# A graph attention and feed-forward kernel: a new instruction order on every engine, and an end without a common barrier

## The chip, the cores and the metric

The kernel runs on the 8 cores of one Trainium2 chip; every core runs the same program on its own slice of the data, and no core waits for another. The metric is device microseconds of the slowest core. Each core has five instruction streams that run side by side and meet only at semaphores: TensorE (PE, matmuls), VectorE (DVE), ScalarE (ACT), GpSimd (POOL) and SyncE (SP, which only issues DMAs here).

## What is computed

A two-layer, eight-head graph attention over 4 graphs of 512 nodes, added to `x`, and then a two-layer feed-forward whose weights are quantised to -1, 0, 1 and whose activations are quantised per row. Cut to what matters:

```python
def gat_layer(x, adj, W, a_self, a_neigh, b):
    feat = jnp.einsum('nf,hfo->hno', x, W)
    e = leaky_relu(attn_self[:, :, None] + attn_neigh[:, None, :], 0.2) + MASK_VAL * (1.0 - adj)[None]
    out = jnp.einsum('hnm,hmo->hno', jax.nn.softmax(e, -1), feat) + b[:, None, :]
    return jax.nn.elu(concat_heads(out))

def act_quant(x):                      # per row
    scale = 127.0 / jnp.clip(jnp.max(jnp.abs(x), -1, keepdims=True), 1e-5)
    return jnp.clip(jnp.round(x * scale), -128, 127) / scale
def weight_quant(w):                   # one scale for the whole matrix
    scale = 1.0 / jnp.clip(jnp.mean(jnp.abs(w)), 1e-5)
    return jnp.clip(jnp.round(w * scale), -1, 1) / scale

x = x + vmap(per_graph)(ctx_512, layernorm(x))              # adj is the normalised x, MASK_VAL -1e10
h = jax.nn.silu(act_quant(layernorm(x)) @ weight_quant(W1).T)   # 512 -> 2048
x = x + act_quant(h) @ weight_quant(W2).T                       # 2048 -> 512
```

With a mask of -1e10 times a continuous number, each row of the softmax picks one node, unless two entries of the row are very close. The kernel computes that case (`one_neighbour`) and beside it a small number, the verdict, that says whether this was allowed; where it was not, the general path (`general_attention`, `feed_forward`) computes everything again. With these inputs the general path is jumped over.

## The kernel before

A core owns 256 of 512 rows, as two tiles t = 0 and 1 of 128 rows. All loads are issued on SP in one fixed order: x, the context, the attention weights, then the two feed-forward matrices, each 4 MB in 9 loads. Weight matrix i (0 or 1) passes through these steps, cut into 8 pieces of 128x1024 (16 half pieces for the sums):

- **sums** of absolute values, on ACT or DVE as the table `SUMS` says, each as soon as its load has landed; `weight_total(i)` on PE adds over partitions, and `weight_scale(i)` on DVE makes the scale (L987 to L990);
- **rounding** of each piece to int16 with that scale, on ACT, POOL or DVE as the table `ROUND` says (L839, L640, L995);
- **clip(i, f)** on DVE (L1004), two pieces at a time, to bf16 numbers -1, 0, 1. Only then can a matmul read them.

The rows pass through: `two_hops`, `turn_ctx`, `gat_first`, `gat_second(t)` on PE (L686, L696, L704, L713) with exponentials on ACT and the rest of the ELU on DVE; `add_attention` and `norm_x` on DVE; `turn_x(t)` on PE (L739), copied to SBUF by ACT (`copy_xT`, L859); `hidden(t, f)` on PE (L750, four matmuls each); `silus` on ACT (L868); `hidden_max`, `scale_h`, `round_h` on DVE (L1008 to L1020); `turn_h(t)` on PE (L757); `copy_hT`, three on ACT (L874) and one on DVE; `project` on PE (L770, 32 matmuls); `result(t)` on DVE (L1036); the stores, t = 0 from SP, t = 1 from ACT (L924).

The proof rides along: POOL squares the rows of x (`graph_squares`), then all of w1 (`w1_squares`, L608, the tree L577 and L610); `proof_rows` on PE (L722 to L724) waits for these and stands in PE's queue ahead of `weight_total(0)`. `spread_factors` on POOL (L620 to L628) makes the verdict, and stands in POOL's queue ahead of the first rounding. `keep_clock(n)` is n matmuls on zeros (L664) that nobody reads; they only keep PE busy.

The order on each engine is the order in which the code is written. At the end, SP and ACT wait for their stores, all five engines meet at the barrier that closes the block (L545), each loads the verdict into a register (L1121) and jumps over the general path (bacc.py:44).

Of the kernel before, what the change touches and what calls it, by code (L numbers as in the profile page):

```python
# [4 lines left out]
FP32 = mybir.dt.float32  # L5
# [404 lines left out]
def one_neighbour(nc, A, wq, wdeq, ident, ident16, verdict, sb, pb, sem):  # L410
# [53 lines left out]
    junk = sb("squares_junk", [P, D], FP32)  # L464
    sq = hid[:, 1].rearrange("p (t n) -> p t n", t=RT)
    norms = sb("norms", [P, 8], FP32)
    ctx_row = sb("ctx_norm_row", [1, 1], FP32)
    ctx_ss = sb("ctx_sumsq", [P, 1], FP32)
    rt0 = sb("norm_row", [1, 8], FP32)
# [15 lines left out]
    ps_total = [bank[2], bank[1]]  # L485
# [9 lines left out]
    NORMS = N_W1 + KD  # L495
# [14 lines left out]
    def each(name, n=OT):  # L510
# [11 lines left out]
    pick_mm, pick_ready, hop_mm, hop_dve, hop_act = (one(n) for n in ("pick_mm", "pick", "hop_mm", "hop_dve", "hop_act"))  # L522
# [5 lines left out]
    hq, hTt, hqT_act, hqT_dve = one("hq"), each("hTt"), each("hqT_act"), each("hqT_dve")  # L528
    f2, outr, stored = (each(n) for n in ("f2_", "outr", "stored"))
    act_norms, pool_norms, v_in, v_mm, v_set, row_set, factors_set = (one(n) for n in (  # L530
        "act_norms", "pool_norms", "v_in", "v_mm", "v_set", "row_set", "factors"))
    spread_sq, spread_set, verdict_ready = (one(n) for n in ("spread_sq", "spread", "verdict"))
# [12 lines left out]
    with nc.Block() as block:  # L545
        @block.sync
        def _(sp):
            def load(i, n):
                at, width = FF_LOADS[n]
                stretch = A[("ff1", "ff2")[i]][P * at:P * (at + width)].rearrange("(p c) -> p c", p=P)  # L550
                sp.dma_start(raw[i][:, at:at + width], stretch).then_inc(ff_in[i][n], 16)

            for t in range(RT):
                sp.dma_start(X[:, t, :], A["x"][t * P:(t + 1) * P]).then_inc(x_in[t], 16)  # L554
            sp.dma_start(ctxp[:], A["ctxp"]).then_inc(ctx_in, 16)
            sp.dma_start(w0[:], A["w0"]).then_inc(w0_in, 16)
            for n in range(3):
                load(0, n)
# [626 lines left out]
```

## Time and profile before

| | |
|---|---|
| time, median of 3 runs | 86.92 us (86.47 to 87.21) |
| time of the profiled execution | 86.87 us |
| span of its slowest core (core 1), first to last instruction | 85.1 us |
| spans of the 8 cores | 83.9 to 85.1 us |
| mean granted TensorE clock of the cores | 0.815 to 0.865 of full speed |
| busy: PE, DVE, POOL, ACT | 55.7, 48.6, 38.7, 37.2 us |
| end of the second `result` on DVE | 77.73 us |

No engine is busy for more than 65% of the span, and the loads end before the middle of it. So the time is in the order of things: the reader has to look for the places where an engine stands still, and ask who releases it. The profile's chain of waits, followed back from the end, puts 14% of the span down to an engine that waited for nothing that the profile shows.

### The profile page before, as it was taken

What the parts mean: (1) busy time and instruction counts of PE and PEld (TensorE: products, weight loads), DVE (VectorE), ACT (ScalarE), POOL (GpSimd) and SP (SyncE); (2) the same over time, 40 slices, a digit from 0 to 9 for tenths busy, and PEclk for the clock granted to TensorE, in tenths of its full rate; (3) what the DMA queues carried; (4) which work ended last, traced back from release to release, by engine and by line L of the source; (5) the groups of instructions that cost most, each with busy time, mean ns of one, the idle gap of its engine ahead of it and who ended that gap; (6) DMA issues with size and microseconds to landing.
All of it is one profiled execution on the core that took longest, in us unless ns stands there. A gap on an engine that the chain in (4) does not pass through costs nothing.

```text
span 85.1 us, 796 instructions; the slowest of 8 cores (83.9 to 85.1 us)
## 1 busy us (share of the span) xinstructions
PE 55.7 (65%) x222; PEld 27.4 (32%) x222; DVE 48.6 (57%) x83; ACT 37.2 (44%) x60; POOL 38.7 (46%) x65
## 2 busy tenths in 40 slices
PE   2997299999999100299914289994029999991000
PEld 1354177663443000154401133441028363340000
DVE  3333635407719995038049964999999599624000
ACT  4263633149649950000920099999305849000000
POOL 5600999978889998538896003000002920000000
PEclk9999655799999997556999555899755699999955
DMA  0959999999999999971000000000000000003200
GB/s 7 257 120 297 277 331 320 335 329 312 331 319 321 327 324 339 334 262 53 0 0 0 0 0 4 4 0 0 0 0 0 0 0 0 8 0 137 110 15 8
DMA packets 4332, 11.66 MB, mean 137 GB/s; under 512 B 481, under 2 KB 481, under 8 KB 4322
## 3 DMA queue, kind: packets, MB, share of 16 engines
q1 hardware_dynamic: 4176, 11.28, 42.9%
q10 hardware_dynamic: 146, 0.27, 0.8%
q8 instruction: 3, 0.05, 0.3%
q14 instruction: 7, 0.06, 0.2%
HBM read 11.02 MB, written 0.52 MB: 136 GB/s over the span
## 4 chain that ended last, share of the span: by engine, by line
PE 36%; DVE 20%; issue 14%; DMA 7%; POOL 7%; ACT 5%; SPq 2%; DVEq 0%; ACTq 0%
PE bank_pair L770 9%; PE bank_pair L713 8%; DMA x_graph<-in_x 7%; DVE w_sums L945 5%; PE bank_pair L686 4%; DVE h_block_max L1008 4%; PE bank_pair L664 4%; PE bank_pair L696 3%; PE bank_pair L757 3%; ACT w1q L839 2%; DVE w1q L1004 2%; SPq L554 2%; DVE x_centred L969 1%; POOL x_rstd L634 1%; POOL w1q L640 1%
## 5 line engine op out<-in xcount | busy, mean ns | idle before, releaser
L664 PE MATMUL bank_pair<-clock_fill 128*128 128x512 bf16 x42 | 14.4, 500 | 1.6 <-DVE clock_fill L1053 1.6
L577 POOL TENSOR_TENSOR hidden<-hidden 128x1024 f32<-128x1024 f32 (+8 forms) x18 | 12.7, 704 | 1.4
L750 PE MATMUL bank_pair<-w1q,xqT 128*128 128x512 bf16 x32 | 9.4, 460 | 2.9 <-DVE w1q L1004 2.9
L945 DVE TENSOR_REDUCE w_sums<-ff_raw 128x1 f32<-128x1024 f32 (+1 forms) x8 | 9.2, 1145 | 2.1 <-DMA ff_raw<-in_ff 2.1
L640 POOL TENSOR_SCALAR w2q<-ff_raw,w_scale 128x1024 int16<-128x1024 f32 x2 | 3.2, 1591 | 12.5 <-DVE w_scale L990 12.5
L664 PEld LDWEIGHTS bank_pair<-clock_fill 128*128 128x128 bf16 x42 | 5.0, 126 | 7.8 <-issue 3.9
L859 ACT ACTIVATE xqT<-bank_pair 128x512 bf16<-128x512 f16 x2 | 1.2, 597 | 14.4 <-PE bank_pair L739 14.4
L770 PE MATMUL bank_pair<-w2q,hqT 128*128 128x512 bf16 x32 | 7.4, 379 | 0.0
L713 PE MATMUL bank_pair<-w,hT 128*128 128x512 f32 x16 | 7.1, 597 | 0.1
L750 PEld LDWEIGHTS bank_pair<-w1q,xqT 128*128 128x128 bf16 x32 | 3.5, 113 | 8.6 <-issue 6.6
L1004 DVE TENSOR_SCALAR w1q<-w1q 128x2048 bf16<-128x2048 int16 x4 | 3.6, 900 | 4.5 <-POOL w1q L640 3.4
L583 POOL TENSOR_TENSOR hidden<-x_graph 128x2048 f32<-128x2048 f32 x1 | 3.6, 3599 | 5.0 <-DMA x_graph<-in_x 5.0
L874 ACT ACTIVATE hqT<-bank_pair 128x1024 bf16<-128x1024 f16 x3 | 3.0, 1022 | 6.0 <-PE bank_pair L757 6.0
L934 DVE MAX8 top<-x_graph 128x8 f32<-128x512 f32 x4 | 2.7, 695 | 5.0 <-DMA x_graph<-in_x 5.0
L722 PE MATMUL bank_pair<-norms,ones 128*1 128x7 f32 x2 | 0.2, 172 | 7.7 <-issue 7.7
L832 ACT ACTIVATE w1q<-ff_raw 128x1024 bf16<-128x1024 f32 (+1 forms) x5 | 4.8, 962 | 0.7 <-DMA ff_raw<-in_ff 0.7
L686 PE MATMUL bank_pair<-pickT,other_than_largest 128*128 128x256 bf16 x16 | 3.6, 419 | 2.1 <-ACT other_than_largest L821 2.1
L1008 DVE TENSOR_REDUCE h_block_max<-hidden 128x1 f32<-128x1024 f32 x4 | 4.8, 1208 | 0.0
L821 ACT ACTIVATE other_than_largest<-x_graph,top 128x512 bf16<-128x512 f32 x4 | 2.8, 721 | 4.5 <-DVE top L934 4.5
L868 ACT ACTIVATE hidden<-bank_pair,x_dequant 128x1024 f32<-128x1024 f32 x4 | 4.4, 1104 | 0.0
L839 ACT ACTIVATE w1q<-ff_raw,w_scale 128x1024 int16<-128x1024 f32 x4 | 4.4, 1138 | 0.0
L713 PEld LDWEIGHTS bank_pair<-w,hT 128*128 128x128 f32 x16 | 3.0, 190 | 4.3 <-issue 4.3
(108 smaller groups left out, 103.4 us busy)
## 6 DMA issues: line engine op xcount, KB each, us to landing
ff_raw<-in_ff SPq DMA_DIRECT2D x14, 512.0 KB, 15.1
w<-in_w SPq DMA_DIRECT2D x5, 256.0 KB, 11.3
x_graph<-in_x SPq DMA_DIRECT2D x4, 256.0 KB, 4.2
ff_raw<-in_ff SPq DMA_DIRECT2D x4, 256.0 KB, 15.9
ctx<-in_ctxp SPq DMA_DIRECT2D x1, 266.0 KB, 6.8
out<-result SPq DMA_DIRECT2D x1, 256.0 KB, 2.1
out<-result ACTq DMA_DIRECT2D x1, 256.0 KB, 2.1
b<-in_b ACTq DMA_DIRECT2D x1, 4.0 KB
```

The costliest lines, as they stand in the source:

```text
L577: link(nc.gpsimd.tensor_tensor(rows[:, :, 0:width], rows[:, :, 0:width], rows[:, :, width:2 * width], ALU.add))
L664: nc.tensor.matmul(unused, fill[:, 0:P], fill[:], start=True, stop=True)
L686: last = nc.tensor.matmul(ps_hop[c // 2][:, c % 2 * OWN:(c % 2 + 1) * OWN], other[:, m, c * P:(c + 1) * P], pickT[:, m, :], start=(m == 0) ...
L713: last = nc.tensor.matmul(ps_g[t], hT[:, c * OWN + t * P:c * OWN + (t + 1) * P], w1[:, c, :], start=False, stop=(c == KD - 1))
L750: last = nc.tensor.matmul(ps_1[t][f], xqT[:, t, kc, :], w1q[:, f, kc, :], start=(kc == 0), stop=(kc == KD - 1))
L770: last = nc.tensor.matmul(ps_out[t], hqT[:, t, kc, :], w2q[:, kc, :], start=(kc == 0), stop=(kc == KF - 1))
L832: nc.scalar.activation(halves(wq, i, first, count), halves(raw, i, first, count), ACT.Abs, accum_out=wsums[:, i, n:n + 1]).then_inc(summed ...
L839: nc.scalar.activation(piece(wqi, i, j), piece(raw, i, j), ACT.Copy, scale=wscale[:, i:i + 1]).then_inc(rounded[i]["act"], 1)
L868: nc.scalar.activation(hid[:, t, first * D:(first + count) * D], src[:, at:at + count * D], ACT.Silu, scale=xdq[:, t:t + 1]).then_inc(silu ...
L945: nc.vector.tensor_reduce(wsums[:, i, n:n + 1], halves(raw, i, first, count), AX.X, ALU.add, apply_absolute_value=True).then_inc(summed[i] ...
L1004: nc.vector.tensor_scalar(wq[i][:, s], wqi[i][:, s], -1.0, 1.0, ALU.max, ALU.min).then_inc(wq_done[i], 1)
L1008: link.add(nc.vector.tensor_reduce(hmx[:, t, n:n + 1], hid[:, t, first * D:(first + count) * D], AX.X, ALU.max, apply_absolute_value=True))
```

## The change

Three things change; what is computed stays the same.

**Order and place of the work.** The squares of w1 leave POOL and become one ACT instruction (128x2048). The verdict's arithmetic moves behind POOL's three roundings of the first matrix. ACT takes seven of the nine sums of the second matrix (before: four of eight), DVE two. DVE copies the first transposed x tile, POOL rounds the first hidden tile (`round_h(0)`), ACT makes both copies after `two_hops`. On PE the second `turn_x` stands behind three `hidden` instead of one, and the fills are 48 instead of 42, at other places.

PE between the second attention layer and the hidden layer, before:

```order
L713 MATMUL bank_pair<-w,hT 128x512 x8
L722 MATMUL bank_pair<-norms,ones 1x7
L723 MATMUL bank_pair<-ident,slack 1x128
L724 MATMUL bank_pair<-ident,ctx_sumsq 1x128
L664 MATMUL bank_pair<-clock_fill 128x512 x4
L732 MATMUL bank_pair<-w_sums,ones 128x9
L664 MATMUL bank_pair<-clock_fill 128x512 x4
L739 MATMUL bank_pair<-ident,x_rounded 128x128 x4
L664 MATMUL bank_pair<-clock_fill 128x512 x12
L750 MATMUL bank_pair<-w1q,xqT 128x512 x4
L739 MATMUL bank_pair<-ident,x_rounded 128x128 x4
L750 MATMUL bank_pair<-w1q,xqT 128x512 x28
```

and now, where L713 to L715 are the proof's rows and L721 is `weight_total(0)`:

```order
L705 MATMUL bank_pair<-w,hT 128x512 x8
L713 MATMUL bank_pair<-norms,ones 1x4
L714 MATMUL bank_pair<-ident,slack 1x128
L715 MATMUL bank_pair<-ident,ctx_sumsq 1x128
L656 MATMUL bank_pair<-clock_fill 128x512 x8
L721 MATMUL bank_pair<-w_sums,ones 128x9
L728 MATMUL bank_pair<-ident,x_rounded 128x128 x4
L656 MATMUL bank_pair<-clock_fill 128x512 x8
L739 MATMUL bank_pair<-w1q,xqT 128x512 x12
L728 MATMUL bank_pair<-ident,x_rounded 128x128 x4
L739 MATMUL bank_pair<-w1q,xqT 128x512 x20
```

The same twelve places; the fills stand ahead of the weight total, and two more `hidden` ahead of the second tile's transposes.

ACT from the first silu to the store, before:

```order
L868 ACTIVATE hidden<-bank_pair,x_dequant 128x1024
L832 ACTIVATE w2q,w_sums<-ff_raw 128x1024
L868 ACTIVATE hidden<-bank_pair,x_dequant 128x1024
L874 ACTIVATE hqT<-bank_pair 128x1024 x2
L839 ACTIVATE w2q<-ff_raw,w_scale 128x1024
L874 ACTIVATE hqT<-bank_pair 128x1024
L839 ACTIVATE w2q<-ff_raw,w_scale 128x1024 x2
L924 DMA out<-result 128x512
```

(its last rows; a sum L832 stood ahead of each silu L868) and now:

```order
L863 ACTIVATE hidden<-bank_pair,x_dequant 128x1024
L822 ACTIVATE w2q,w_sums<-ff_raw 128x1024 x2
L853 ACTIVATE xqT<-bank_pair 128x512
L848 ACTIVATE x_squares,x_sumsq<-x_centred 128x512
L822 ACTIVATE w2q,w_sums<-ff_raw 128x1024
L863 ACTIVATE hidden<-bank_pair,x_dequant 128x1024
L822 ACTIVATE w2q,w_sums<-ff_raw 128x1024
L822 ACTIVATE w2q,w_sums<-ff_raw 128x512
L863 ACTIVATE hidden<-bank_pair,x_dequant 128x1024 x2
L828 ACTIVATE w2q<-ff_raw,w_scale 128x1024 x3
L869 ACTIVATE hqT<-bank_pair 128x1024 x3
L925 DMA out<-result 128x512
```

All sums now stand ahead of the second tile's silus, and all three roundings ahead of the three copies.

POOL from the proof's last row value to its end, now (before, `w1_squares` and `spread_factors` stood at the head of this piece):

```order
L598 TENSOR_SCALAR slack<-far 128x1
L618 TENSOR_SCALAR x_var_eps<-x_sumsq 128x1
L619 TENSOR_TENSOR x_rstd<-x_var_eps,neg_half 128x1
L624 TENSOR_SCALAR w1q<-ff_raw,w_scale 128x1024 x3
L618 TENSOR_SCALAR x_var_eps<-x_sumsq 128x1
L619 TENSOR_TENSOR x_rstd<-x_var_eps,neg_half 128x1
L606 TENSOR_SCALAR small<-norm_row 1x1
L607 TENSOR_SCALAR small<-small,norm_row 1x1
L612 TENSOR_TENSOR small<-small,half 1x1
L613 TENSOR_SCALAR verdict<-small 1x1
L630 TENSOR_SCALAR h_rounded<-hidden,h_absmax 128x2048
L624 TENSOR_SCALAR w2q<-ff_raw,w_scale 128x1024 x2
```

(three rows of the verdict's arithmetic are left out between L607 and L612). Nothing stands between the square root of tile 0 and the roundings any more.

**No block.** The five programs are called one after the other outside any block, so no barrier closes them.

**The end.** Each engine waits for the verdict's semaphore, loads the verdict and branches when its own part is over; SP and ACT wait for their stores behind the branch.

The core of the diff:

```diff
-    junk = sb("squares_junk", [P, D], FP32)
+    junk = hid[:, 0]
-    NORMS = N_W1 + KD
+    NORMS = N_W1 + 1
-    SUMS = [[("dve", 0, 2), ("act", 2, 2), ("dve", 4, 2), ("dve", 6, 2), ("act", 8, 2), ("act", 10, 2), ("act", 12, 2),
-             ("act", 14, 1), ("dve", 15, 1)],
...
+             ("dve", 14, 1), ("dve", 15, 1)],
+            [("act", 0, 2), ("act", 2, 2), ("act", 4, 2), ("dve", 6, 2), ("act", 8, 2), ("act", 10, 2), ("act", 12, 2),
+             ("act", 14, 1), ("dve", 15, 1)]]
+    ROUND = [["dve", "pool", "act", "act", "pool", "act", "pool", "act"],
+             ["act", "act", "act", "dve", "dve", "dve", "pool", "pool"]]
...
-    with nc.Block() as block:
-        @block.sync
-        def _(sp):
+    def sync_program(sp):
...
-            sp.wait_ge(stored[0], 16)
...
-                pe.wait_ge(act_norms, 4)
-                pe.wait_ge(pool_norms, 1)
+            pe.wait_ge(act_norms, 5)
...
         two_hops()
-        turn_ctx()
         bias_second(0)
+        turn_ctx()
+        keep_clock(2, bank[1])
         gat_first()
         bias_second(1)
+        keep_clock(4, bank[1])
...
+        def copy_hops(half):
+            act.wait_ge(hop_mm, half + 1)
+            nc.scalar.activation(hopT[:, 2 * half:2 * half + 2].rearrange("p c n -> p (c n)"), ps_hop[half], ACT.Relu,
+                                 bias=ones[:, 0:1]).then_inc(hop_copied, 1)
...
+        for c in range(KD):
+            act.wait_ge(w1_in[c], 16)
+        square_norm(norms[:, N_W1:N_W1 + 1], w1[:].rearrange("p c d -> p (c d)"), 4)
...
-            for t in range(RT):
-                largest(t)
+        largest(0)
+        largest(1)
             copy_pick(0)
             copy_pick(1)
+        largest(2)
+        largest(3)
...
             weight_scale(0)
+        round_piece(0, 0)
+        copy_xT(0)
             dequant_x(0)
+        clip(0, 0)
+        elu_second(1)
             clip(0, 1)
...
+    sync_program(nc.sync)
...
+        for eng in (nc.sync, nc.gpsimd, nc.tensor, nc.scalar, nc.vector):
+            eng.wait_ge(verdict_ready, 1)
         proved = nc.values_load(verdict[0:1, 0:1], min_val=0, max_val=1)
         with nc.If(proved == 0):
+            nc.sync.wait_ge(stored[0], 16)
+            nc.scalar.wait_ge(stored[1], 16)
+            nc.all_engine_barrier()
...
+        nc.sync.wait_ge(stored[0], 16)
+        nc.scalar.wait_ge(stored[1], 16)
```

## Rows read from the trace of the kernel before

**Rows 1.** Chain that ended last, in order of time: start us, us, what

```profile
27.95 7.74 issue
...
36.19 0.23 PE bank_pair L724
```

**Rows 2.** Timeline of POOL: start us, us, engine line op, tiles, count, idle before

```profile
35.34 0.24 POOL L610 TENSOR_SCALAR norms<-hidden 128x4 f32<-128x4 f32 x1
...
42.41 3.75 POOL L640 TENSOR_SCALAR w1q<-ff_raw,w_scale 128x1024 int16<-128x1024 f32 x3
```

**Rows 3.** Timeline of DVE, from the first weight scale to the second

```profile
38.76 0.16 DVE L990 RECIPROCAL w_scale<-w_dequant 128x1 f32<-128x1 f32 x1
...
43.65 1.53 DVE L1004 TENSOR_SCALAR w1q<-w1q 128x2048 bf16<-128x2048 int16 x1 [3.41 <-POOL w1q L640]
...
48.95 0.74 DVE L995 TENSOR_SCALAR w1q<-ff_raw,w_scale 128x1024 int16<-128x1024 f32 x1
...
51.47 0.69 DVE L1004 TENSOR_SCALAR w1q<-w1q 128x2048 bf16<-128x2048 int16 x1 [0.34 <-ACT w1q L839]
...
59.00 1.21 DVE L1008 TENSOR_REDUCE h_block_max<-hidden 128x1 f32<-128x1024 f32 x1
...
60.83 1.28 DVE L1020 TENSOR_SCALAR h_rounded<-hidden,h_absmax 128x2048 f16<-128x2048 f32 x1
...
65.23 0.16 DVE L990 RECIPROCAL w_scale<-w_dequant 128x1 f32<-128x1 f32 x1
```

**Rows 4.** Timeline of ACT

```profile
40.34 0.60 ACT L859 ACTIVATE xqT<-bank_pair 128x512 bf16<-128x512 f16 x1 [8.67 <-PE bank_pair L739]
...
49.26 2.18 ACT L839 ACTIVATE w1q<-ff_raw,w_scale 128x1024 int16<-128x1024 f32 x2
...
51.95 1.04 ACT L832 ACTIVATE w2q<-ff_raw 128x1024 bf16<-128x1024 f32 x1
...
52.99 1.10 ACT L868 ACTIVATE hidden<-bank_pair,x_dequant 128x1024 f32<-128x1024 f32 x1
...
64.86 1.94 ACT L874 ACTIVATE hqT<-bank_pair 128x1024 bf16<-128x1024 f16 x2 [4.64 <-PE bank_pair L757]
...
77.77 0.38 ACTq L924 DMA_DIRECT2D out<-result  x1
```

**Rows 5.** Timeline of PE

```profile
37.90 0.43 PE L732 MATMUL bank_pair<-w_sums,ones 128*128 128x9 f32 x2
...
40.14 2.75 PE L664 MATMUL bank_pair<-clock_fill 128*128 128x512 bf16 x12
...
49.18 8.39 PE L750 MATMUL bank_pair<-w1q,xqT 128*128 128x512 bf16 x28 [0.45 <-DVE w1q L1004]
...
69.42 7.44 PE L770 MATMUL bank_pair<-w2q,hqT 128*128 128x512 bf16 x32
```

**Rows 6.** Page: granted TensorE clock in 40 slices of 2.13 us, in tenths

```profile
PEclk9999655799999997556999555899755699999955
```

**Rows 7.** The branch, by line: engine queue, op, count: ns min/median/max, start us

```profile
bacc.py:44 ACTq COMPARE_BRANCH  x1: 54/54/54, 80.8 to 80.8; - x1
...
bacc.py:44 PEldq COMPARE_BRANCH  x1: 4167/4167/4167, 80.9 to 80.9; - x1
```

**Rows 8.** Load of the verdict, by line, on ACT

```profile
L1121 ACTq TENSOR_LOAD <-verdict x1: 474/474/474, 80.3 to 80.3; - x1
```

**Rows 9.** Windows of the tail: stretch, us, busy of five engines, clock, DMA share, GB/s

```profile
81.70:82.30 0.60, 0.00 (x0) 0.00 (x0) 0.00 (x0) 0.00 (x0) 0.00 (x0) 0.50 0.27 55
...
84.00:85.10 1.10, 0.00 (x0) 0.00 (x0) 0.00 (x0) 0.00 (x0) 0.00 (x0) 0.50 0.06 15
```

**Rows 10.** Page: DMA queue, packets, MB, share; and issue to landing

```profile
q8 instruction: 3, 0.05, 0.3%
q14 instruction: 7, 0.06, 0.2%
...
out<-result ACTq DMA_DIRECT2D x1, 256.0 KB, 2.1
```

More of the change, by code:

```diff
@@ L484, in one_neighbour @@
     ps_v = bank[1]
[L485 removed]
+    ps_total = [bank[2], bank[0]]
     ps_1 = [bank[4:6] + bank[2:4], bank[6:8] + bank[4:6]]
@@ L521, in one_neighbour @@
     b_ready, top_ready, other_ready = one("b_ready"), one("top"), one("other")
-    pick_mm, pick_ready, hop_mm, hop_dve, hop_act = (one(n) for n in ("pick_mm", "pick", "hop_mm", "hop_dve", "hop_act"))
+    pick_mm, pick_ready, hop_mm, hop_copied = (one(n) for n in ("pick_mm", "pick", "hop_mm", "hop_copied"))
     yT_mm, yT_cp, h0_mm, e0, h0_done, g1_mm, e1, x2_done = (one(n) for n in (
@@ L527, in one_neighbour @@
     f1, silu, hscale = each("f1_"), each("silu"), each("hscale")
[L528 to L532, printed above, removed]
+    hq, hTt, hqT_act, hqT_dve = each("hq"), each("hTt"), each("hqT_act"), each("hqT_dve")
+    f2, outr = (each(n) for n in ("f2_", "outr"))
+    act_norms, v_in, v_mm, row_set, factors_set = (one(n) for n in (
+        "act_norms", "v_in", "v_mm", "row_set", "factors"))
+    spread_sq, spread_set = (one(n) for n in ("spread_sq", "spread"))
     def piece(tensor, i, j):
@@ new lines, in sync_program, with load @@
+    def sync_program(sp):
+        def load(i, n):
+            at, width = FF_LOADS[n]
+            stretch = A[("ff1", "ff2")[i]][P * at:P * (at + width)].rearrange("(p c) -> p c", p=P)
+            sp.dma_start(raw[i][:, at:at + width], stretch).then_inc(ff_in[i][n], 16)
+        for t in range(RT):
+            sp.dma_start(X[:, t, :], A["x"][t * P:(t + 1) * P]).then_inc(x_in[t], 16)
+        sp.dma_start(ctxp[:], A["ctxp"]).then_inc(ctx_in, 16)
+        sp.dma_start(w0[:], A["w0"]).then_inc(w0_in, 16)
+        for n in range(3):
+            load(0, n)
+        for c in range(KD):
+            sp.dma_start(w1[:, c], A["w1"][c]).then_inc(w1_in[c], 16)
+        for n in range(3, len(FF_LOADS)):
+            load(0, n)
+        for n in range(len(FF_LOADS)):
+            load(1, n)
+        sp.wait_ge(outr[0], 1)
+        sp.dma_start(out_v[:, 0, :], res[:, 0, :]).then_inc(stored[0], 16)
@@ L1117, in attention_and_feed_forward @@
         wdeq = sb("w_dequant", [P, 2], FP32)
+        verdict_ready = sem("verdict_ready")
+        stored = [sem(f"stored{i}") for i in range(OT)]
         with ExitStack() as c:
-            one_neighbour(nc, A, wq, wdeq, ident, ident16, verdict, *scope(c))
+            one_neighbour(nc, A, wq, wdeq, ident, ident16, verdict, verdict_ready, stored, *scope(c))
+        for eng in (nc.sync, nc.gpsimd, nc.tensor, nc.scalar, nc.vector):
+            eng.wait_ge(verdict_ready, 1)
         proved = nc.values_load(verdict[0:1, 0:1], min_val=0, max_val=1)
         with nc.If(proved == 0):
+            nc.sync.wait_ge(stored[0], 16)
+            nc.scalar.wait_ge(stored[1], 16)
+            nc.all_engine_barrier()
             x2 = sb("x2", [P, OT, D], FP32)
```

946 lines of the change are left out of this document (464 added, 482 removed).

## The prediction, made before the change was run

> **What bounds the kernel now.** I read the page first, then the chain of waits, the timelines of the four engines between its stations, and last the windows and the lines of the tail, where no engine is counted as busy.
>
> The chain has three stations, each with a large wait ahead of it. *First*, PE ends the second attention layer at 27.95 and stands still for 7.74 us [rows 1]; it waits for the proof's norms, of which POOL's squares of w1 come last, at 35.58 [rows 2]. Because the proof stands ahead of the weight total in PE's queue, the first weight scale is only ready at 38.92, though no load is late. *Second*, POOL's first rounding starts at 42.41 [rows 2], 3.5 us after that scale, since the verdict's arithmetic runs ahead of it; DVE waits 3.41 us for it [rows 3]. *Third*, the second scale is ready at 65.39 [rows 3]: DVE alternates four sums with four maxima of 1.21 us each. From there to the end of the last `result`, 77.73, only roundings, copies and 32 matmuls are left: 12.34 us. Behind 77.73 come 7.36 us more, to the end of the span at 85.09: the last store is issued at 77.77 [rows 4] and lands 2.1 us later [rows 10], then the barrier, the load of the verdict (0.47 us [rows 8]), and a branch that takes PE 4.17 us and seems to take ACT 0.05 [rows 7].
>
> So the sum goes by four terms to the end of `result`, and a fifth behind it. Its base is the profiled execution, 86.87 us, 0.05 under the median of the three runs; 1.78 of it lies outside the span and stays.
>
> **Term 1, up to the end of the second attention layer: +0.5.** Twelve more fills stand here; twelve took 2.75 us [rows 5]. Most stand where PE waits for a copy or an exponential of ACT anyway. If none were hidden: +2.75. Against it: the clock was at half in slices 4 to 7 [rows 6]; were the fills to lift that whole stretch, half of its 6.8 us would come back, -3.4. I take +0.5, near the row that the order shows. The layer ends at 28.45.
>
> **Term 2, to the first weight scale: -6.9 in all.** POOL's squares leave the path. ACT's square of 128x2048 has no row; by the 1.04 us of the 128x1024 sum [rows 4] it lies between 1.04 and 2.1, and it runs while PE is still in the layer, so it costs nothing; without that cover it would cost at most its 2.1. Then PE goes through the proof's three rows (35.69 to 36.42, 0.73 [rows 1]), eight fills (1.83 by 2.75 / 12 [rows 5]) and the total; from its start to the scale it is 38.92 - 37.90 = 1.02 [rows 3, 5]. 28.45 + 0.73 + 1.83 + 1.02 = 32.03, before 38.92.
>
> **Term 3, from the first scale to the second: 16.3 us instead of 26.5.** Walk along DVE: its rounding (0.74) is held up by POOL's first one (3.75 / 3 = 1.25 [rows 2]), 2.0; the copy of the x tile, which DVE never did before (between 0.4 and ACT's 0.60 [rows 4], taken 0.5), and two small instructions, 0.4; clip(0,0), 0.69 alone but 1.53 beside a POOL rounding [rows 3], taken 1.1; an ELU half, by estimate a pass of the size of the clip's 0.69; clip(0,1), 0.8. That is 5.5; four matmuls more (1.0), and ACT's first silu can start 6.5 behind the scale, at 38.5. From there ACT is the chain: silu 1.0, two sums 2.1, the second copy of x 0.6: 42.2. PE then does hidden(1,0) and hidden(0,3), eight matmuls at the mean of 8.39 / 28 = 0.30 [rows 5], 2.4: 44.6, with ACT's square and one more sum beside it. Silu 1.0, sum 1.04, half a sum 0.7: 47.3. Total and scale, 1.02: 48.35. Before: 65.39. The verdict's arithmetic now ends on POOL somewhere beside ACT's sums, off the path, since nobody needs it until an engine has finished.
>
> **Term 4, from the second scale to the end of `result`: 14.5 instead of 12.34.** Here the change gives something back. ACT still has two silus (2.0, to 49.3), three roundings (2.18 / 2 each [rows 4], 3.3) and three copies (1.94 / 2 each [rows 4], 2.9): 55.5. Beside it DVE does two maxima, the scale and its `round_h` (1.21, 1.21, 0.6, 1.28 [rows 3]), to 52.7, and POOL its own `round_h(0)`, 2048 columns at 1.25 per 1024, 2.5, from 47.4 to 49.9; both are early enough for ACT's copies, with 1 to 2 us of cover, and would cost what exceeds that. Behind the last copy 28 of the 32 matmuls remain, at 7.44 / 32 [rows 5], 6.5: 62.0. With the result on DVE: 62.85. The net to here is 77.73 - 62.85 = 14.9 us.
>
> **Term 5, the tail: 4.2 instead of 7.36.** Barrier gone, and the branch overlaps the store: PE, free early, branches under the last matmuls. ACT is last: issue 0.42, load of the verdict 0.47 [rows 4, 8], branch. What the branch costs ACT the trace does not show directly: 0.05 is ACT's own row, 4.17 is PE's [rows 7]. But in a window where no engine works and no store is under way, 81.70 to 82.30, 55 GB/s arrive, 33 KB, and in 84.00 to 85.10 another 16 KB [rows 9]. The only queues left are the instruction queues, with blocks of about 16 KB (q8) and 8 KB (q14) [rows 10]: one of the first and two of the second make 33 KB, so three engines fetch code behind the branch, not PE alone; the second, 16 KB, burst is two of them going on at 84.0, 3.2 us behind ACT's branch. I take ACT for one of the two and 3.2 for its stall (bounds 0.05 and 4.17): 0.42 + 0.47 + 0.1 + 3.2 = 4.2. The store lands 2.1 behind its issue, under this. The span ends at 67.05, and the time is 67.05 + 1.78 = **68.8 us**.
>
> Two rules of the Trainium skill bear on this. "Runtime: NRT & Kernel Launch", section Instruction fetch mechanics, says that a taken branch whose target is outside the fetched pages forces a fetch before execution goes on; by that rule the 0.05 us of ACT's row would not be its price, and the tail would be near the 4.2 above; the trace's 33 KB agree. "SBUF — State Buffer", section Who interferes with whom, speaks against the change: GpSimd and some VectorE instructions take one port pair in turn, and the second stands still for the whole of the first. By it, each of DVE's clips beside a POOL rounding could cost a whole rounding more; the 1.53 against 0.69 agree.
>
> **Rivals.**
> *The branch costs ACT nothing* (0.05, its own row). Then the landing of the store ends the span, 62.85 + 0.04 + 2.1 + 0.1: 65.1, time 66.9. For it speaks only that row; against it the two bursts.
> *DVE and POOL hardly collide*, term 3 shrinks by up to 0.84 per clip and 1.25 for the rounding, some 2: 66.9. Against it: the 1.53.
> *The early branch buys nothing*: the engines reach the verdict in turn and the tail stays at 7.36: 72.0. Against it: the verdict is written beside ACT's sums, 15 us before anybody asks.
> *The clock falls in the middle*: twelve matmuls of term 3 and 28 of term 4 at half speed, 0.46 instead of 0.30 and 0.23, 1.9 + 6.4: 77.1. It was at half in slices 22 to 25 and 28 to 31 [rows 6], but at full for the last 32.
> *Slower than before: TensorE stays at its lower level, 1.2 GHz, throughout.* Place: all of PE. Price: about 7 more in the attention layer, an estimate (slices 8 to 13, 12.8 us that end near 27.95, were at full clock [rows 6]; matmuls that would take twice as long are taken to fill some half of them), 2 in the fills, 8.3 as above, 3.4 in the other twenty hidden matmuls, 2 in fills and transposes at the end: 22.7, or 91.5 us. It decides from 18.1 us of loss, so it needs nearly every stretch; half the slices were at full clock with fewer fills.
>
> **How the numbers follow.** Forecast 68.8 with its own range of 66 to 71.5: 0.62. Free branch: 0.12. No collision: 0.08. Unchanged tail: 0.08. Clock in the middle: 0.08. Low clock throughout: 0.02. All but the last end below 78, so faster by over 1% 0.97, within 1% 0.01, slower by over 1% 0.02; a change of under 1% could not be told from none. The range takes in term 1's gain and the free branch below, the unchanged tail and a part of a clock loss above: 65.0 to 73.5.
>
> **What would show it.** Right: no idle gap on PE behind the attention layer; first scale near 32, second near 48; the sums end on ACT before the second tile's silus; the end of `result` near 63, and some 4 us behind it the end of the span on ACT, with PE's branch record ended long before. Wrong: a first silu much later than 6.5 us behind the scale (term 3), a wait of PE for ACT's copies beyond 56 (term 4), or an ACT that goes on at once behind its branch (term 5).

## The result, and the profile after

| | before | after |
|---|---|---|
| time, median | 87.06 us (86.47 to 87.24, 4 runs) | 68.83 us (68.59 to 74.23, 4 runs) |
| ratio, 95% interval | | 0.7915 [0.7847, 0.7983] |
| profiled execution, and span of its slowest core | 86.87, 85.1 us (core 1) | 68.86, 67.4 us (core 4) |
| spans of the 8 cores | 83.9 to 85.1 us | 65.0 to 67.4 us |
| mean granted TensorE clock of the cores | 0.815 to 0.865 | 0.949 to 0.992 |

The ratio compares executions in which both halves of the chip ran alike; the one of 74.23 us, where cores 4 to 7 were granted only 0.81 to 0.85 of the clock, is not in it. Run again beside some of the experiments, the changed kernel took 68.85 us (67.89 to 72.41), ratio 0.7859 [0.7803, 0.7916].

The page of the changed kernel: busy time of each engine, the granted clock in 40 slices of 1.69 us, and the last store from issue to landing.

```profile
PE 54.1 (80%) x224; PEld 26.1 (39%) x228; DVE 40.0 (59%) x81; ACT 40.8 (61%) x66; POOL 28.4 (42%) x52
...
PEclk9999999999999999999999559955999999999999
...
out<-result ACTq DMA_DIRECT2D x1, 256.0 KB, 3.2
```

The work is nearly the same, 54.1 us of PE instead of 55.7, but it fills 80% of the span. POOL lost ten microseconds, chiefly the squares of w1. The clock, which fell four times before [rows 6], now falls only in slices 22, 23, 26 and 27 (counted from 0). And the last store takes 3.2 us, where the kernel before took 2.1 [rows 10].

The chain that ended last, in order of time (start us, us, what):

```profile
22.17 6.87 PE bank_pair L705 x16
...
29.47 1.73 PE bank_pair L656 x8
...
32.01 1.68 POOL w1q L624
...
37.00 1.88 PE bank_pair L739 x4
...
38.98 1.12 ACT hidden L863
...
53.27 2.75 ACT hqT L869 x3
...
57.66 4.71 PE bank_pair L759 x21
```

The second attention layer ends at 29.04. Behind it there is no wait of 7.74 us any more [rows 1]: PE goes through the proof, its fills and the weight total at once. POOL's first rounding starts at 32.01, not at 42.41 [rows 2]. From 38.98 on the chain runs mostly on ACT, to its last copy, and then on PE to the last matmul.

DVE's timeline, the two scales, the first clip and the last `result`:

```profile
31.74 0.16 DVE L1003 RECIPROCAL w_scale<-w_dequant 128x1 f32<-128x1 f32 x1
...
33.79 1.54 DVE L1017 TENSOR_SCALAR w1q<-w1q 128x2048 bf16<-128x2048 int16 x1 [0.39 <-POOL w1q L624]
...
49.43 0.16 DVE L1003 RECIPROCAL w_scale<-w_dequant 128x1 f32<-128x1 f32 x1
...
61.62 1.61 DVE L1049 SCALAR_TENSOR_TENSOR result<-bank_pair,h_absmax,x_after_attention 128x512 f32<-128x512 f32 x2 [2.21 <-PE bank_pair L759]
```

These answer to [rows 3]: the scales are ready at 31.91 and 49.59 instead of 38.92 and 65.39, and `result` ends at 63.23 instead of 77.73. DVE now waits 0.39 us for POOL's first rounding, not 3.41, but the first clip still takes 1.54 us beside POOL, against 0.69 alone.

Where ACT and PE wait for each other in the middle stands in ACT's timeline, and in PE's beside it (in brackets the idle time before, and who ended it):

```profile
38.98 1.12 ACT L863 ACTIVATE hidden<-bank_pair,x_dequant 128x1024 f32<-128x1024 f32 x1 [1.47 <-PE bank_pair L739]
...
42.07 0.58 ACT L853 ACTIVATE xqT<-bank_pair 128x512 bf16<-128x512 f16 x1
...
45.39 1.11 ACT L863 ACTIVATE hidden<-bank_pair,x_dequant 128x1024 f32<-128x1024 f32 x1 [1.09 <-PE bank_pair L739]
```

```profile
42.71 6.18 PE L739 MATMUL bank_pair<-w1q,xqT 128*128 128x512 bf16 x20 [1.94 <-ACT xqT L853]
```

PE has the second x tile transposed by 40.8 and stands still for 1.94 us, because ACT's copy of it is queued behind two sums; then ACT stands still in its turn for the next hidden block.

The end, by line (count: ns min/median/max, start us): the branch on PE and ACT, and ACT's wait for the last store behind it, with which the span ends.

```profile
L1157 PEldq COMPARE_BRANCH  x1: 3609/3609/3609, 60.5 to 60.5; - x1
...
L1157 ACTq COMPARE_BRANCH  x1: 54/54/54, 64.2 to 64.2; - x1
...
L1158 ACTq EVENT_SEMAPHORE  x1: 17/17/17, 67.4 to 67.4; - x1
```

PE branches at 60.5 beside its last matmuls, and its 3.61 us are over before ACT gets there. ACT's branch has a row of 0.054 us, but its next instruction comes at 67.38, 3.15 us behind that row. The Trainium skill, "Runtime: NRT & Kernel Launch", section Instruction fetch mechanics, has a taken branch wait for its target's code when that has not been fetched; these 3.15 us agree.

### The profile page after: what moved, and what is told of

Same layout as the page of the kernel before. It is cut to its first block, busy times and chain, and to the rows that moved or that the text cites. A ratio compares the mean times of both kernels' runs of the same rounds, so it can differ in the third digit from the quotient of the medians.

```text
span 67.4 us, 786 instructions; the slowest of 8 cores (65.0 to 67.4 us)
## 1 busy us (share of the span) xinstructions
PE 54.1 (80%) x224; PEld 26.1 (39%) x228; DVE 40.0 (59%) x81; ACT 40.8 (61%) x66; POOL 28.4 (42%) x52
## 4 chain that ended last, share of the span: by engine, by line
PE 60%; ACT 19%; DVE 6%; issue 5%; POOL 2%; ACTq 0%; DVEq 0%
PE bank_pair L656 14%; PE bank_pair L705 10%; PE bank_pair L759 9%; PE bank_pair L739 7%; PE bank_pair L660 6%; ACT w2q L822 5%; ACT hidden L863 5%; ACT w2q L828 5%; ACT hqT L869 4%; PE bank_pair L678 3%; PE bank_pair L664 3%; PE bank_pair L696 3%; PE bank_pair L688 3%; POOL w1q L624 2%; DVE w1q L1017 2%
## 5 line engine op out<-in xcount | busy, mean ns | idle before, releaser
L739 PE MATMUL bank_pair<-w1q,xqT 128*128 128x512 bf16 x32 | 10.7, 504 | 4.6 <-DVE w1q L1017 2.7
L822 ACT ACTIVATE w2q<-ff_raw 128x1024 bf16<-128x1024 f32 (+1 forms) x7 | 6.9, 983 | 0.0
L949 DVE TENSOR_REDUCE w_sums<-ff_raw 128x1 f32<-128x1024 f32 (+1 forms) x7 | 6.7, 984 | 0.0
L573 POOL TENSOR_TENSOR hidden<-hidden 128x1024 f32<-128x1024 f32 (+8 forms) x9 | 6.0, 668 | 0.7
L956 DVE SCALAR_TENSOR_TENSOR elu_exp_first<-elu_exp_first,bank_pair 128x512 f32<-128x512 f32 x2 | 1.4, 686 | 7.3 <-ACT elu_exp_first L838 7.3
L624 POOL TENSOR_SCALAR w1q<-ff_raw,w_scale 128x1024 int16<-128x1024 f32 x3 | 4.3, 1445 | 2.0 <-DVE w_scale L1003 2.0
L759 PEld LDWEIGHTS bank_pair<-w2q,hqT 128*128 128x128 bf16 x32 | 3.0, 98 | 4.2 <-DVE w2q L1017 1.1
L822 ACT ACTIVATE w1q<-ff_raw 128x1024 bf16<-128x1024 f32 x4 | 4.2, 1049 | 0.0
## 6 DMA issues: line engine op xcount, KB each, us to landing
w<-in_w SPq DMA_DIRECT2D x5, 256.0 KB, 10.6
```

The source lines that it names most:

```text
L573: link(nc.gpsimd.tensor_tensor(rows[:, :, 0:width], rows[:, :, 0:width], rows[:, :, width:2 * width], ALU.add))
L624: nc.gpsimd.tensor_scalar(piece(wqi, i, j), piece(raw, i, j), wscale[:, i:i + 1], 0.0, ALU.mult, ALU.add).then_inc(rounded[i]["pool"], 1)
L739: last = nc.tensor.matmul(ps_1[t][f], xqT[:, t, kc, :], w1q[:, f, kc, :], start=(kc == 0), stop=(kc == KD - 1))
L759: last = nc.tensor.matmul(ps_out[t], hqT[:, t, kc, :], w2q[:, kc, :], start=(kc == 0), stop=(kc == KF - 1))
L822: nc.scalar.activation(halves(wq, i, first, count), halves(raw, i, first, count), ACT.Abs, accum_out=wsums[:, i, n:n + 1]).then_inc(summed ...
L949: nc.vector.tensor_reduce(wsums[:, i, n:n + 1], halves(raw, i, first, count), AX.X, ALU.add, apply_absolute_value=True).then_inc(summed[i] ...
```

## Experiments

The reasons to be tested are: the tail is worth 3.2 us, and ACT's branch sets it (against: the landing of the store does); the squares of w1 and the verdict's arithmetic held two stations in a row, so that their gains add (against: the second gives back what the first gains); and term 1 is larger than 0.5 because of the fills and the clock.

**The end put back.** The changed order, with the programs in a block again:

```diff
-    sync_program(nc.sync)
...
+    with nc.Block() as block:
+        @block.sync
+        def _(sp):
+            sync_program(sp)
+            sp.wait_ge(stored[0], 16)
...
```

> The changed kernel with the end of the kernel before: the programs stand in a block again, SP and ACT wait for their stores, all engines meet at the barrier and only then load the verdict and branch. Theory (term 5: the new tail is worth 7.36 - 4.2 = 3.2 us): 68.8 + 3.2 = 72.0 us, with PE's branch of about 4 us as the last record again. Rival (the early branch buys nothing, the landing of the store and the branch of ACT cost as much as the barrier did): 68.8 us.

It took 71.87 us (71.29 to 72.02), ratio 0.8274 [0.8236, 0.8312]. `result` ends at 63.24, as in the changed kernel, and the span at 70.4: the tail is 7.2 us. Its page:

```profile
out<-result ACTq DMA_DIRECT2D x1, 256.0 KB, 2.1
```

So the early branch is worth 3.0 us, and in the same order, with no engine branching beside it, the store lands in 2.1.

**The new end alone.** The kernel before, without its block, each engine branching when its own part is over:

```diff
+        for eng in (nc.sync, nc.gpsimd, nc.tensor, nc.scalar, nc.vector):
+            eng.wait_ge(verdict_ready, 1)
         proved = nc.values_load(verdict[0:1, 0:1], min_val=0, max_val=1)
...
+        nc.sync.wait_ge(stored[0], 16)
+        nc.scalar.wait_ge(stored[1], 16)
```

> The kernel before with nothing changed but its end: no block, each engine waits for the verdict, loads it and branches when its own part is over, SP and ACT wait for their stores behind the branch. Theory (the tail is an addend that does not depend on the order ahead of it): 86.9 - 3.2 = 83.7 us. Rival (the tail of the changed kernel is short only because its PE is free early enough; here PE is too, so this would be seen in a longer tail than 4.2 us behind the last result): 86 to 87 us.

83.65 us (83.63 to 83.67), ratio 0.9656 [0.9624, 0.9689]. Its last `result` and its last store:

```profile
76.27 1.61 DVE L1043 SCALAR_TENSOR_TENSOR result<-bank_pair,h_absmax,x_after_attention 128x512 f32<-128x512 f32 x2 [2.81 <-PE bank_pair L778]
```

```profile
out<-result ACTq DMA_DIRECT2D x1, 256.0 KB, 4.2
```

`result` ends at 77.88 and the span at 82.1, 4.2 us later. The tail is an addend: 3.0 us in either order. Here the store, issued at 77.91, lands at the very end of the span, so in this order the landing and ACT's branch can't be told apart.

**The squares on ACT.** The kernel before, one edit:

```diff
-            w1_squares()
             spread_factors()
...
+            square_norm(norms[:, N_W1:N_W1 + 1], w1[:].rearrange("p c d -> p (c d)"), 4)
             exp_second(0)
```

> The kernel before with one edit: the squares of w1 are one ACT instruction of 128x2048 ahead of the first exponential of the second layer, not POOL's product and tree; the norm rows are four instead of seven. Theory (term 2: POOL's squares held up the proof, and with it the total, the scale and, through the verdict's arithmetic, POOL's first rounding): the first scale comes near 31.2 instead of 38.9 and POOL's first rounding near 34.7 instead of 42.4, both 7.7 us earlier, and nothing behind takes it back: 86.7 - 7.7 = 79.0 us. Rival (the second station, POOL's verdict and DVE's sums, gives it back, or ACT's square delays the exponentials by its 2 us): 81 to 84 us.

79.94 us (79.69 to 81.02), ratio 0.916 [0.9099, 0.922]: 7.3 us gained. DVE's first scale and POOL's first rounding:

```profile
31.17 0.16 DVE L980 RECIPROCAL w_scale<-w_dequant 128x1 f32<-128x1 f32 x1
```

```profile
35.11 3.76 POOL L629 TENSOR_SCALAR w1q<-ff_raw,w_scale 128x1024 int16<-128x1024 f32 x3
```

Both come 7.3 to 7.6 us earlier than before [rows 2, 3], and little of it is given back.

**The verdict's arithmetic behind the roundings.** The kernel before, one edit:

```diff
-            spread_factors()
             root(0)
             round_pieces(0, range(NP))
             root(1)
+            spread_factors()
```

> The kernel before with one edit: POOL's arithmetic of the verdict stands behind its three roundings of the first matrix and the second square root, no longer ahead of them. Theory (the second station is POOL's: its rounding starts 3.4 us earlier, right behind the scale, and the first clip then waits for ACT's rounding, which ended at 41.9, so 1.7 of the 3.4 are gained there and up to 0.8 more because DVE's centring no longer runs beside a POOL rounding): 86.7 - 2.5 = 84.2 us. Rival (the copy of the x tile and the fills on PE hold up the first hidden matmul just as long): 86 to 87 us.

84.68 us (84.33 to 84.76), ratio 0.9701 [0.9649, 0.9753]: 2.6 us, of the 3.0 by which POOL's row moved from 42.41 [rows 2] to

```profile
39.41 4.17 POOL L640 TENSOR_SCALAR w1q<-ff_raw,w_scale 128x1024 int16<-128x1024 f32 x3 [2.51 <-DVE w_scale L990]
```

**Both.** The two edits together.

> The kernel before with both edits: the squares of w1 on ACT, and the verdict's arithmetic behind POOL's first three roundings. Theory (two stations in a row, so the gains add): 86.7 - 7.7 - 1.9 = 77.1 us. Against the 72.0 of the changed order with the old end, 5 us are then left for the new places of the sums, the roundings, the copies and the fills. Rival (the first move has taken what the second could give): 79.0 us.

77.44 us (77.07 to 77.73), ratio 0.8867 [0.8818, 0.8916]: 9.8 us by the medians, and 7.3 + 2.6 = 9.9. They add. Its two scales:

```profile
32.57 0.16 DVE L980 RECIPROCAL w_scale<-w_dequant 128x1 f32<-128x1 f32 x1
...
56.53 0.16 DVE L980 RECIPROCAL w_scale<-w_dequant 128x1 f32<-128x1 f32 x1
```

They still stand 24.0 us apart, against 26.5 before and 17.7 in the changed kernel. From here to the changed order with the old end are 5.9 points of the ratio, 5.2 us: the new places of the sums, roundings, copies and fills. That share was not taken apart further.

**The second store on SP.** The changed kernel with one edit; behind it what was expected of the changed kernel run again, for comparison:

```diff
+        sp.wait_ge(outr[1], 1)
+        sp.dma_start(out_v[:, 1, :], res[:, 1, :]).then_inc(stored[1], 16)
...
-        act.wait_ge(outr[1], 1)
-        act.dma_start(out_v[:, 1, :], res[:, 1, :]).then_inc(stored[1], 16)
```

> The changed kernel with the second store issued from SP instead of ACT, so that ACT loads the verdict and branches when its last copy is done, some 7 us before the end. SP's branch was followed 0.8 us later by SP's next instruction, ACT's 3.2 us later. Theory (ACT's branch, 3.2 us until it goes on, sets the end): the end becomes the landing of the store, 2.1 to 3.2 us behind its issue, so the span is 1.0 to 2.1 us shorter and the time 66.7 to 67.8 us. Rival (the landing of the store sets the end, and ACT only notices it): 68.8 us, no change.

> The changed kernel once more, for the comparison with the two kernels that move its stores, whose difference from it is about 1 us. Both theories: 68.8 us, ratio 0.79; the tail behind the last result 4.2 us again.

68.45 us (67.83 to 68.68), ratio 0.7894 [0.7862, 0.7925]; by the times it can't be told from the changed kernel (0.7915 and, run again, 0.7859). The profiled execution tells more:

```profile
61.60 1.61 DVE L1049 SCALAR_TENSOR_TENSOR result<-bank_pair,h_absmax,x_after_attention 128x512 f32<-128x512 f32 x2 [2.20 <-PE bank_pair L761]
```

`result` ends at 63.21, as before the edit, and the span at 66.4: a tail of 3.2 instead of 4.17 us. So in the changed kernel ACT's branch does set the end, but by 1.0 us only, for the landing is right under it.

**Both stores behind the branch.** The changed kernel, the stores in the taken side:

```diff
+        with nc.Else():
+            for t, eng in ((0, nc.sync), (1, nc.scalar)):
+                eng.wait_ge(outr[t], 1)
+                eng.dma_start(out_v[:, t, :], res[:, t, :]).then_inc(stored[t], 16)
+                eng.wait_ge(stored[t], 16)
```

> The changed kernel with both stores moved behind the branch, into its taken side: SP and ACT load the verdict and branch as soon as their own work is done (SP after its last load, ACT after its last copy) and issue the stores from there. Theory (ACT's branch sets the end, and its code fetch also slows the store that runs beside it, 3.2 us from issue to landing instead of 2.1): the last store lands 2.1 us behind its issue and nothing follows, so the span ends at 63.2 + 0.1 + 2.1 = 65.4 instead of 67.4 and the time is 66.8 us. Rival (the landing takes 3.2 us anyway): 67.8 us. Rival (the landing sets the end already): 68.8 us.

67.97 us (67.2 to 69.08), ratio 0.7808 [0.777, 0.7845], 0.9 us under the changed kernel by the medians, though the intervals of the ratios overlap. The store still takes

```profile
out<-result ACTq DMA_DIRECT2D x1, 256.0 KB, 3.1
```

although ACT's own branch is long over. The first rival holds. What else runs then is the code that the other engines fetch: the trace has instruction blocks of 16 and 8 KB between 63.6 and 66 us, some of them 1 us long, beside the store's packets. In the order with the old end they come behind it. That they slow it is argued from this; it was not tried apart.

**The start.** Why term 1 is larger than 0.5 shows in the first 13 us of a late and an early core of the changed kernel, run again. PE's timeline on core 4:

```profile
1.62 3.60 PE L656 MATMUL bank_pair<-clock_fill 128*128 128x512 bf16 x8 [1.62 <-DVE clock_fill L1065]
5.15 3.77 PE L660 MATMUL bank_pair<-ones_row,b_plus 1*128 1x256 f32 x8
8.86 1.03 PE L669 MATMUL bank_pair<-ident_bf,other_than_largest 128*128 128x128 bf16 x8
9.68 2.76 PE L656 MATMUL bank_pair<-clock_fill 128*128 128x512 bf16 x6
```

and on core 7:

```profile
4.93 1.99 PE L660 MATMUL bank_pair<-ones_row,b_plus 1*128 1x256 f32 x8
6.86 0.62 PE L669 MATMUL bank_pair<-ident_bf,other_than_largest 128*128 128x128 bf16 x8
7.31 1.46 PE L656 MATMUL bank_pair<-clock_fill 128*128 128x512 bf16 x6
10.13 1.92 PE L678 MATMUL bank_pair<-pickT,other_than_largest 128*128 128x256 bf16 x16 [1.36 <-ACT other_than_largest L811]
```

All cores begin at the lower level, 1.2 GHz: the first fills start 0.43 us apart. Core 7 is at 2.4 GHz from 4.6 us on, and its six fills take 1.46 us. Core 4 stays at 1.2 GHz through the bias matmuls (one row deep), the transposes and the six fills, 2.76 us, and rises only behind 14 us. It reaches the two hops at 12.44, core 7 at 10.13. In the profiled run of the result seven cores of eight were late like this, and the kernel's time is that of the slowest. The two tries below and the middle ran on another chip than this changed kernel, so what compares them is the ratio, each against the kernel before on the same chip.

First try: the fills of that place away, and DVE's maxima first, as before the change.

```diff
         turn_other(1)
-        keep_clock(6, bank[3])
         two_hops()
...
         largest(1)
+        largest(2)
+        largest(3)
         copy_pick(0)
         copy_pick(1)
-        largest(2)
-        largest(3)
```

> The changed kernel with the work ahead of the two hops as in the kernel before: the six fills behind the first transposes are gone, and DVE takes all four maxima of x before the copies of the picks. In the changed kernel five of eight cores or more start their first stage at half the rate (fills 0.43 us apart until about 14 us, 0.216 afterwards) and reach the two hops at 12.44; the others are at 10.1 to 10.5. Theory (on the slow starters the six fills, 2.6 us there, and the late maxima put the hops off; this is where term 1 was larger than 0.5): the hops of the slow starters move to 10.5, the first scale from 32 to about 30.3, and with half to all of that kept to the end the time is 67.0 to 68.0 us. Rival (the fills earn their time by the clock: without them it falls again at 9 to 16 us, as in the kernel before, and the second layer ends at 29 as now): 68.8 us.

70.15 us (68.83 to 71.43), ratio 0.8081 [0.8037, 0.8125]: slower than the changed kernel. The late cores gain as expected (core 5 is at the hops at 10.50), but now the early ones lose their clock. Core 7, the slowest, PE's timeline:

```profile
9.71 3.60 PE L678 MATMUL bank_pair<-pickT,other_than_largest 128*128 128x256 bf16 x16 [1.99 <-ACT other_than_largest L810]
...
15.24 3.78 PE L688 MATMUL bank_pair<-two_hopsT,ctx 128*128 128x256 f32 x8
```

It has 1.99 us of idle time where the fills stood, and the hops take 3.60 us instead of 1.92, the eight matmuls behind them 3.78 instead of the 1.99 us that core 5 takes. The second layer ends at 30.9 here and at 30.5 on core 0; on the other six cores it ends between 27.1 and 28.5, before the 29.04 of the result. The rival holds on the cores that set the time: there the fills earn theirs.

Second try: the shallow matmuls moved into that gap, and more fills ahead.

```diff
-        keep_clock(8, bank[3])
-        pe.wait_ge(b_ready, 1)
-        bias_first()
+        keep_clock(16, bank[3])
         pe.wait_ge(consts, 3)
         turn_other(0)
         turn_other(1)
-        keep_clock(6, bank[3])
+        pe.wait_ge(b_ready, 1)
+        bias_first()
```

(and DVE's maxima as above)

> The changed kernel with three edits of its first 10 us: sixteen fills instead of eight at the start, the eight bias matmuls (one row deep) moved from behind them to behind the first transposes, where the six fills stood, and DVE's four maxima ahead of the copies of the picks. Theory (the slow start comes of the shallow bias matmuls, which stand between the fills and the first real work: the cores that had not yet risen when the fills ended stayed at half rate all through them): every core is at full rate before 9 us, the hops start near 10 on all of them, and the spread of the eight spans (2.5 us) shrinks: 66.8 us. Rival (when a core's rate rises has nothing to do with what PE runs): half the cores stay slow until 14 us, their first transposes come at 8.5 and the hops at 10.5 or later: 68.0 to 68.8 us.

67.61 us (67.24 to 67.85), ratio 0.7795 [0.776, 0.7829]. PE's timeline of its slowest core:

```profile
1.62 6.25 PE L656 MATMUL bank_pair<-clock_fill 128*128 128x512 bf16 x16 [1.62 <-DVE clock_fill L1064]
7.71 0.61 PE L669 MATMUL bank_pair<-ident_bf,other_than_largest 128*128 128x128 bf16 x8
8.25 1.99 PE L660 MATMUL bank_pair<-ones_row,b_plus 1*128 1x256 f32 x8
10.17 1.92 PE L678 MATMUL bank_pair<-pickT,other_than_largest 128*128 128x256 bf16 x16
```

All eight cores are at 2.4 GHz before 7.6 us and reach the hops between 9.77 and 10.38. In the seven profiled executions with the old start, 31 of 56 cores were late (first transposes 1.03 us and not 0.62); in the two with the new one (here and in the last experiment), none of 16. This speaks for the theory, that a late start comes of what PE runs, but less strongly than the counts suggest: on the chip of this run the old start had only 4 of 16 late. Whether the added fills or the moved bias matmuls do it was not tried apart.

Of the 2.3 us at the hops, core 2 has 1.7 left at the first scale (30.19), 1.2 at the second (48.43) and 0.8 at the end of `result` (62.47). By the medians 1.2 us are gained, by the ratios 0.6 (0.7859 to 0.7795). The granted clock of this core is 0.84 to 0.90 between 24 and 32 us, where the changed kernel's core 4 had 1.00; that it takes the rest back is argued from this.

**The middle.** The changed kernel with four moves between the scales:

```diff
+        clip(0, 1)
         elu_second(1)
-        clip(0, 1)
...
+        clip(0, 3)
         hidden_max(0, 0, 0, 2)
         sum_piece(1, 3)
-        clip(0, 3)
...
         turn_x(1)
-        hidden(1, 0)
         hidden(0, 3)
+        hidden(1, 0)
...
-        sum_piece(1, 4)
         copy_xT(1)
         square_x(1)
+        sum_piece(1, 4)
```

> The changed kernel with four moves between the two scales: DVE clips the second quarter of the first matrix ahead of the second tile's ELU, and the last quarter ahead of the first maximum; PE does the fourth hidden block of tile 0 right behind the second tile's transposes, while it waited there for ACT's copy; ACT copies the second x tile and squares it one sum earlier. Theory (term 3: ACT is the chain from the first silu to the last copy, and its idle 0.6 to 1.5 us ahead of the first silu and 0.8 to 1.1 us ahead of the next are the only slack in it): ACT's last copy ends 1.2 us earlier, 67.6 us. Rival (the chain is PE's and DVE's there, and what ACT saves it waits for later): 68.8 us.

68.23 us (67.8 to 68.5), ratio 0.7854 [0.7817, 0.7891]: 0.6 us by the medians, and not told apart by the ratios. ACT's timeline on core 0, one that starts early:

```profile
35.53 1.11 ACT L863 ACTIVATE hidden<-bank_pair,x_dequant 128x1024 f32<-128x1024 f32 x1 [0.23 <-PE bank_pair L739]
...
38.54 0.60 ACT L853 ACTIVATE xqT<-bank_pair 128x512 bf16<-128x512 f16 x1 [0.86 <-PE bank_pair L728]
...
41.73 1.10 ACT L863 ACTIVATE hidden<-bank_pair,x_dequant 128x1024 f32<-128x1024 f32 x1
```

The waits of 1.47 and 1.09 us are down to 0.23 and none, with 0.86 new ahead of the copy; `result` ends at 59.54 on this core, and at 60.6 to 61.1 on the early cores of the changed kernel. But core 1, the one late starter of this execution, ends at 62.62, and it is the time.

**All three together**: the start, the middle and the stores behind the branch.

> The changed kernel with three groups of edits together: the start of the run with sixteen early fills and the bias matmuls behind the first transposes, the four moves between the two scales, and both stores behind the branch. Theory (the four moves are worth 1.2 us on a core that starts early, 0.4 on one that starts late, and with the new start all cores start early; the stores are worth 0.9): 67.6 - 1.2 - 0.9 = 65.5 us. Rival (the gains only add as they were measured against the changed kernel, 1.1, 0.5 and 0.8, from 68.8): 66.4 us. Rival (the clock, which the new start already lowered between 23 and 40 us, falls further where the moves close PE's gaps): 67.0 us or more.

67.15 us (66.35 to 68.79), the shortest median of all, with a range that covers that of the new start alone; no ratio is given, because its cores were granted from 0.854 to 0.995 of the clock in one execution, and others of them in the next. Two cores of the profiled one show it in a table of windows (stretch, us, busy of PE, PEld, DVE, ACT, POOL, granted clock, DMA share, GB/s). Core 3:

```profile
28.00:32.00 4.00, 3.89 (x20) 1.73 (x17) 2.21 (x9) 3.92 (x6) 1.79 (x2) 0.81 0.99 329
...
52.00:56.00 4.00, 3.98 (x16) 1.46 (x15) 3.89 (x8) 0.75 (x1) 0.00 (x0) 0.81 0.03 8
```

Core 4:

```profile
28.00:32.00 4.00, 2.83 (x18) 1.37 (x16) 3.20 (x10) 3.99 (x7) 2.46 (x2) 1.00 0.99 359
...
52.00:56.00 4.00, 4.00 (x19) 1.81 (x20) 3.11 (x7) 0.00 (x0) 0.00 (x0) 1.00 0.02 6
```

Core 3 is granted 0.81 from 24 us to the end, outside one deeper fall, core 4 full clock all the way; their last `result` ends at 61.28 and 59.03. The last rival holds in part: on cores 2 and 3 the clock falls, though not to half; why there and not on core 4, which runs the same program, stays open. Nor does the new start settle everything: core 7 is up as early as the others, waits 0.45 us ahead of the hops, is granted 0.67 and 0.50 of the clock in the stretches 10 to 12 and 12 to 14 us, and takes 3.49 us for the hops, for which 1.92 was enough in the new start alone. The next step would be fewer fills on this kernel; it was not tried.

## Why the prediction was right, and where it was not

The total, 68.8 against 68.83, is better than its parts: their misses, of up to 1.4 us, cancel, and that is luck. By stations, with what each term measured in the profiled execution:

| | predicted | measured | off |
|---|---|---|---|
| end of the second layer (term 1) | 28.45 | 29.04 | +0.6 |
| from there to the first scale (term 2) | 3.58 | 2.87 | -0.7 |
| first to second scale (term 3) | 16.3 | 17.7 | +1.4 |
| second scale to the end of `result` (term 4) | 14.5 | 13.6 | -0.9 |
| tail (term 5) | 4.2 | 4.17 | 0.0 |
| outside the span | 1.78 | 1.46 | -0.3 |

- **Term 1 was mis-sized.** +0.5 was taken between 2.75 and -3.4; it is +1.1. The step that failed is that one number for the fills: on a core that starts late they run at 1.2 GHz and cost 2.76 us, on one that starts early 1.46, and the layer ended at 29.04 and 26.73 on two cores of the same run. What the prediction did not see is that the slow cores set the time.
- **Term 2 was right in its result, but left out a wait.** The squares of w1 held the path, and moving them alone is worth 7.3 us. The proof's rows (0.43 us for 0.73) and the total (0.72 for 1.02) were shorter than taken, for their rows before came from a stretch in which the clock was down [rows 6]. But the total also needs DVE's last sum of the first matrix. Before, on DVE:

```profile
25.99 2.44 DVE L961 SCALAR_TENSOR_TENSOR x_after_attention<-gat_out,x_graph 128x512 f32<-128x512 f32 x1
...
28.47 2.44 DVE L969 TENSOR_SCALAR x_centred<-x_after_attention,x_sum 128x512 f32<-128x512 f32 x1
...
32.46 0.68 DVE L945 TENSOR_REDUCE w_sums<-ff_raw 128x1 f32<-128x512 f32 x1
```

  That sum ended at 33.14, later than the 32.03 forecast for the scale itself. In the kernel with only the squares on ACT the two passes take 0.69 and 0.49, the sum ends at 30.13, and PE waits 1.68 us for it ahead of the total; in the changed kernel DVE's sums end at 30.34. So the move frees DVE as well as the proof. Without that the scale would have come some 3 us later, an estimate: 30.34 and the 3.7 us that the two passes lost before, against the 31.03 at which PE's total began. The Trainium skill's rule of the shared port ("SBUF — State Buffer", Who interferes with whom) agrees: the 2.44 us passes ran beside POOL's squares.
- **Term 3 was mis-sized**, by 1.4: 7.1 from the scale to the first silu where 6.5 was taken, and 10.6 from there to the second scale where 9.8 was taken. The order of the walk was right. DVE was even early, with the second clip done 4.9 behind the scale and not 5.5, and the second copy of x ended 3.7 behind the first silu, as taken. What failed is the price of PE's matmuls: "four matmuls more (1.0)" took 1.9, and 2.1 to the start of the silu (at the 0.30 each that the prediction uses next, they would have been 1.2); the eight at 2.4 took 2.7 to the next silu; and from the last sum to the scale it took 1.4 and not 1.02, because PE was still in `hidden`. Where they ran, the clock was down for a part of the time, in slices 22, 23, 26 and 27 (two windows of the changed kernel: stretch, us, busy of PE, PEld, DVE, ACT, POOL, granted clock, DMA share, GB/s):

```profile
37.00:41.00 4.00, 3.77 (x12) 1.35 (x12) 3.82 (x9) 2.53 (x5) 0.00 (x0) 0.58 0.15 58
...
45.00:49.00 4.00, 4.00 (x16) 1.78 (x15) 1.96 (x5) 3.61 (x6) 2.18 (x6) 0.72 0.00 0
```

- **Term 4 was right in kind** (the stage gives something back: 13.6 instead of 12.34), and 0.9 smaller: ACT's two silus were nearly over when the scale came, and the roundings started at 50.05.
- **Term 5 was right in its sum** and in ACT's stall (3.15 for 3.2, where the 3.2 rested on a choice between two values), but its cover was wrong: "the store lands 2.1 behind its issue, under this". It lands 3.2 behind it, 0.9 before ACT goes on. Without the stall, 1.0 us would have been gained and not the 1.9 of the first rival.
- **The rivals.** A free branch and a useless early branch fall by the store on SP and the old end. No collision falls by the first clip's 1.54 us. The clock in the middle came in two short stretches, inside term 3, and not in term 4's 28 matmuls. The low clock throughout didn't come.

## What to carry to other kernels

Look for the station that everything waits for, and ask which of the inputs is late there only because of its place in a queue: two such moves were worth 9.8 of the 18.2 us here, and they added. Where the time is that of the slowest core, read the first microseconds of all cores, not of one. And cost a fill by what its place does: taking six away made this kernel slower; with real work moved into their place, and eight more fills ahead, it was somewhat faster.

## What was not expected of the hardware

- The level of TensorE at the start differs from core to core: some were at 2.4 GHz from 4.6 us, others from 12 to 14 us on, in one execution. Which cores were late differed between executions; with sixteen fills of full depth ahead, all eight were up by 7.6 us. The granted clock shows 1.00 in these first slices, while the fills start 0.43 us apart, twice the 0.216 of later; at the start the durations have to be read, not that row.
- There is a granted clock of 0.81 between the two levels, in which eight fills take 2.27 us instead of 1.89. In the profiled executions it came in the four kernels with a changed start or middle; these ran on other chips than the other experiments, so kernel and chip are not told apart. The Trainium skill, "TensorE: Matmul & The Clock Gate", The HAM clock gate, names a limiter that takes a whole die (cores 0 to 3, or 4 to 7) to 13/16; the size agrees, but in the kernel with all three changes it held cores 2 and 3 while cores 0 and 1 of the same die had 1.00 in the same windows.
- ACT's store of 256 KB takes 2.1 us where nothing branches beside it, and 2.8 to 4.0 us on the eight cores of the changed kernel. SP's store, issued 0.86 us earlier, takes 2.0 there, although PE's branch is under way beside it.
